# Two attention layers and two mixtures of experts: scores contracted over 32 rows a head, on row tiles of TensorE, in place of head-masked copies

**Trace summary.** How to read it: one execution, slowest core, us unless ns; L and a number is a source line. 1 busy time by engine, 2 the same in 40 slices (tenths; PEclk the granted TensorE clock), 3 DMA queues, 4 the chain that set the end, 5 groups by cost and what they waited for, 6 DMA issues and landing times. The chain is left out here.

```text
span 268.9 us, 4677 instructions; the slowest of 8 cores (266.5 to 268.9 us)
## 1 busy us (share of the span) xinstructions
PE 220.7 (82%) x1691; PEld 177.0 (66%) x1691; DVE 170.0 (63%) x520; ACT 130.0 (48%) x245; POOL 44.7 (17%) x67
## 2 busy tenths in 40 slices
PE   0389697999999998798999999999699925647791
PEld 0389343757766755476899999999678614427791
DVE  7986999899876297585551346564679153345225
ACT  2019400646677846447955676802146711405950
POOL 8920637550000031001000000000000610001000
PEclk9999955799999999979999999999869965555999
DMA  6910785520000002000110233722000000000000
GB/s 162 271 37 0 162 207 165 155 97 0 4 0 2 0 5 98 0 2 0 49 52 4 73 112 89 203 75 78 1 0 2 2 0 0 0 2 2 0 0 10
DMA packets 7390, 14.26 MB, mean 53 GB/s; under 512 B 883, under 2 KB 1736, under 8 KB 7368
## 3 DMA queue, kind: packets, MB, share of 16 engines
q1 hardware_dynamic: 7368, 13.97, 18.4%
HBM read 12.86 MB, written 0.07 MB: 48 GB/s over the span
## 5 line engine op out<-in xcount | busy, mean ns | idle before, releaser
L517 ACT ACTIVATE P<-ps_sc 128x1024 f32<-128x1024 f32 (+2 forms) x46 | 43.6, 986 | 36.5 <-PE ps_sc L694 36.3
L933 DVE TENSOR_REDUCE m_raw<-ps_ring 128x1 f32<-128x512 f32 (+1 forms) x96 | 52.0, 594 | 5.2 <-PE ps_ring L632 2.7
L527 ACT ACTIVATE P<-ps_sc,cols 128x256 f32<-128x256 f32 (+1 forms) x96 | 33.7, 449 | 22.8 <-PE ps_sc L796 19.4
L809 PE MATMUL ps_ring<-w,P 128*128 128x128 f32 x320 | 38.2, 275 | 0.0
L809 PEld LDWEIGHTS ps_ring<-w,P 128*128 128x128 f32 x320 | 36.9, 192 | 0.2
L632 PE MATMUL ps_ring<-k_m,q 128*128 128x512 f32 x64 | 28.9, 547 | 2.1 <-DMA k_m<-k_st 1.6
L1061 DVE SCALAR_TENSOR_TENSOR x<-ps_ring,comb,x 128x128 f32<-128x128 f32 x39 | 12.2, 347 | 28.9 <-PE ps_ring L809 27.4
L474 ACT ACTIVATE hi_part<-ps_ring,cols 128x256 fp32r<-128x256 f32 (+2 forms) x40 | 18.0, 524 | 20.5 <-PE ps_ring L581 10.0
L632 PEld LDWEIGHTS ps_ring<-k_m,q 128*128 128x128 f32 x64 | 13.7, 226 | 12.4 <-DVE m_raw L933 7.4
L724 PE MATMUL ps_o<-P,v_aug 128*32 128x256 f32 (+1 forms) x384 | 21.5, 349 | 0.2 <-ACT P L517 0.2
L694 PE MATMUL ps_sc<-q,k_m 128*128 128x256 f32 x128 | 21.2, 295 | 0.0
(11 more groups left out here) (149 smaller groups left out, 392.1 us busy)
## 6 DMA issues: line engine op xcount, KB each, us to landing
w<-in_w SPq DMA_DIRECT2D x24, 256.0 KB, 3.6
watt<-in_watt SPq DMA_DIRECT2D x4, 512.0 KB, 5.0
w_raw<-in_w SPq DMA_DIRECT2D x8, 256.0 KB, 3.5
k_m<-k_st SPq DMA_DIRECT2D x8, 128.0 KB, 2.5
rows<-in_rows SPq DMA_DIRECT2D x1, 896.0 KB, 8.7
watt<-in_watt SPq DMA_DIRECT2D x4, 128.0 KB, 4.7
w_raw<-in_mask SPq DMA_DIRECT2D x2, 256.0 KB, 8.7
x<-in_x SPq DMA_DIRECT2D x1, 256.0 KB, 3.1
```

What stands on the lines that cost most here:

```text
L517: act.activation(P[t % PRING][0:p, :, 0:w], ps_sc[t % 2][0:p, :, 0:w], ACT.Exp, scale=float(HD) ** -0.5, **hidden_keys).then_inc(wide_done, 1)
L527: ins = act.activation(dst, src, ACT.Gelu, bias=col(COL_B1 + (L * E + e) * NC + c))
L809: ins = pe.matmul(bank[:, i * 128:(i + 1) * 128], hidden(P[t % PRING], L, c)[:, i * 128:(i + 1) * 128], w, start=c == 0, stop=c == NC - 1)
L933: dve.tensor_reduce(m_raw[i % 2][:, t, g, j:j + 1], bank[:, 0:S if a == 0 else S // HALVES], AX.X, ALU.max).then_inc(bank_done, 1)
```

**Timings so far.**

- Time, median of 3 runs: 271.41 us (270.48 to 271.5)
- Span of the profiled execution: 268.9 us (slowest core; the eight lie between 266.5 and 268.9)
- Busy: TensorE, its weight loads: 220.7 us (82%), 177.0 us
- Busy: VectorE, ScalarE, GpSimd: 170.0 us (63%), 130.0 us, 44.7 us

**Reference program.**

```python
def mha(q_in, kv_in, w, causal=False):            # 16 heads, 8 features each
    q, k, v = heads(q_in @ wq + bq), heads(kv_in @ wk + bk), heads(kv_in @ wv + bv)
    s = einsum('bhqd,bhkd->bhqk', q, k) / sqrt(8)
    if causal: s = where(tril(ones), s, -inf)
    return merge(softmax(s) @ v) @ wo + bo
# layer 0, pre-norm
h = ln(x);  x = x + mha(h, h)
x = x + mha(ln(x), ln(ctx))
h = ln(x);  x = x + top2_moe(h)                   # exact gelu, gates = softmax of the two best logits
# layer 1, post-norm
x = ln(x + mha(x, x, causal=True))
x = ln(x + mha(x, ctx))
x = ln(x + top2_moe(x))
```

**Modification.** K is written straight to `k` (the staging copies, the eight DMAs and the zeroed memory are gone), context keys stay in `kc`, and q has the same layout in all attentions. Each score matmul contracts the 32 rows of one head, rows 32j to 32j+31 of both operands. In attention 2 the causal mask of the first key tile is added by an identity matmul as before; the masks of the later tiles become a 27th row of K (0 or −1e30, added by a one-row matmul in `kproj`) against a 1 in q. Its maxima are taken in 8 steps an item, each of two groups by 256 keys (before 16 of 256 keys), its units hold two heads by two groups by two key blocks, and its exponential has no bias. The maxima of attentions 1 and 3 are taken per head, 4 steps an item (before 4 and 2). `ORDER` loses the step `qzero` and has the new numbers of `max` steps.

```diff
 def n_max(a):
-    return {0: 2 * HT * GH, 1: 2 * HT, 2: 2 * HALVES * GH, 3: 2}[a]
+    return {0: 2 * HT * GH, 1: GH, 2: HALVES * GH, 3: GH}[a]
...
-    max 2 0 0 *10; max 2 0 1; mcols 2 0 0; max 2 0 1; mt 2 0 0; kproj 2 1 1; max 2 0 1 *2; unit 2 0 0 *2;
-    max 2 0 1 *6; wload *3; max 2 0 1 *2; mcols 2 0 1; cvproj 1; unit 2 0 0 *2; mt 2 0 1; vproj 2; ckproj 1;
+    max 2 0 0 *4; mcols 2 0 0; kproj 2 1 1; mt 2 0 0; max 2 0 1 *2; unit 2 0 0 *2;
+    max 2 0 1 *2; wload *3; mcols 2 0 1; cvproj 1; unit 2 0 0 *2; mt 2 0 1; vproj 2; ckproj 1;
...
-        q = [sb("q", [128, NG, S], f32r)] * 4
-        k_st = [sb(f"k_st{i}", [128, 2, S], f32r) for i in range(2)]
-        k_m = sb("k_m", [128, NG, GH, S], f32r)
-        k1 = k_m[:, :, 0, :]
-        q1_m = k_m[:, :, 1, :].rearrange("p g (j n) -> p g j n", j=GH)
+        q = sb("q", [128, NG, S], f32r)
+        k = sb("k", [128, NG, S], f32r)
         kc = [sb(f"kc{L}", [128, NG, SP], f32r) for L in range(2)]
-        kc_m = [sb(f"kc_m{L}", [128, NG, GH, SP], f32r) for L in range(2)]
...
-                    for j in range(GH):
-                        rj = slice(R * j, R * (j + 1))
-                        sp.dma_start(k_m[rj, 2 * gp:2 * gp + 2, j, :].bitcast(f32),
-                                     k_st[gp][rj, :, :].bitcast(f32)).then_inc(k_moved[gp], 16)
...
-            for g in range(NG):
-                pool.memset(k_m[:, g, :, :].bitcast(f32), 0.0).then_inc(zeros_ready, 1)
...
-                    pool.memset(k_m[:, :, 1, :].bitcast(f32), 0.0).then_inc(qzero_ready, 1)
...
-                        pool.tensor_scalar(kc_m[L][:, :, j, :], kc[L][:, :, :].bitcast(f32), col(COL_HEAD + j), None,
-                                           ALU.mult).then_inc(kcm_ready, 1)
...
+                    if a == 2:
+                        pe.wait_ge(masks_ready, 2)
+                        for g in range(2):
+                            ins = pe.matmul(bank[:, g * 256:(g + 1) * 256], hide_r[:, 0:128],
+                                            hide_r[:, 128 + kh * 256:128 + (kh + 1) * 256], start=False, stop=True,
+                                            skip_group_check=True)
...
-                            pe.matmul(bank[:, :], q[a][:, 2 * gp + g, q0 + t * 128:q0 + (t + 1) * 128],
-                                      k_m[:, 2 * gp + g, j, :], start=True, stop=True).then_inc(bank_written, 1)
+                        pe.matmul(bank[:, :], q[rj, 2 * gp + g, q0 + t * 128:q0 + (t + 1) * 128],
+                                  k[rj, 2 * gp + g, :], start=True, stop=True).then_inc(bank_written, 1)
...
-                            pe.matmul(bank[:, 0:256], ident_r[:, :], mask_r[:, ks], start=True, stop=False)
-                            pe.matmul(bank[:, 0:256], q1_m[:, 2 * gp + g, j, :], k1[:, 2 * gp + g, ks],
-                                      start=False, stop=True).then_inc(bank_written, 1)
+                        if kh == 0:
+                            own = mask_r[:, 0:1, :].to_broadcast([128, 2, 128])
+                            pe.matmul(bank[:, :].rearrange("p (g n) -> p g n", g=2)[:, :, 0:128], ident_r[:, :], own,
+                                      start=True, stop=False, skip_group_check=True)
+                        for g in range(2):
+                            ins = pe.matmul(bank[:, g * 256:(g + 1) * 256], q[rj, 2 * gp + g, 0:128],
+                                            k[rj, 2 * gp + g, kh * 256:(kh + 1) * 256], start=kh == 1 and g == 0,
+                                            stop=True, skip_group_check=True)
...
-                        pe.matmul(bank[:, 0:GH * SP], q[a][:, 2 * gp + g, q0 + t * 128:q0 + (t + 1) * 128],
-                                  kc_m[a // 2][:, 2 * gp + g, :, :], start=True, stop=True).then_inc(bank_written, 1)
+                        for t in range(q_tiles(a)):
+                            for g in range(2):
+                                c = (2 * t + g) * SP
+                                ins = pe.matmul(bank[:, c:c + SP], q[rj, 2 * gp + g, q0 + t * 128:q0 + (t + 1) * 128],
+                                                kc[a // 2][rj, 2 * gp + g, :], start=True, stop=True)
...
-                            ins = pe.matmul(sc[:, g, :], k1[:, 2 * gp + g, u * 128:(u + 1) * 128],
-                                            q1_m[:, 2 * gp + g, :, :], start=u > 0, stop=True)
+                            for b in range(2):
+                                for jj in range(2):
+                                    rj = slice(R * (2 * j2 + jj), R * (2 * j2 + jj + 1))
+                                    c = (2 * g + b) * 128
+                                    ins = pe.matmul(sc[:, jj, c:c + 128],
+                                                    k[rj, 2 * gp + g, (2 * kp + b) * 128:(2 * kp + b + 1) * 128],
+                                                    q[rj, 2 * gp + g, 0:128], start=kp == 1 and c == 0, stop=True,
+                                                    skip_group_check=True)
...
                             if a == 0:
-                                keys, p = k_m[:, g, j, kb * 128:(kb + 1) * 128], 128
+                                keys, p = k[rj, g, kb * 128:(kb + 1) * 128], 128
                             else:
-                                keys, p = kc_m[a // 2][:, g, j, 0:SE], SE
-                            ins = pe.matmul(sc[0:p, jj, i * nq:(i + 1) * nq], keys, q[a][:, g, qs], start=True, stop=True)
+                                keys, p = kc[a // 2][rj, g, 0:SE], SE
+                            ins = pe.matmul(sc[0:p, jj, i * nq:(i + 1) * nq], keys, q[rj, g, qs], start=True, stop=True)
...
-                    for r in [slice(0, 128)] if a != 2 else [slice(R * j, R * (j + 1)) for j in range(GH)]:
-                        dst = q[a][:, 2 * gp:2 * gp + 2, queries(a, h)] if a != 2 else \
-                            q1_m[r, 2 * gp:2 * gp + 2, r.start // R, :]
-                        ins = dve.tensor_tensor(dst, maxima[r, :, :], dst.bitcast(f32), ALU.add)
+                    dst = q[:, 2 * gp:2 * gp + 2, queries(a, h)]
+                    dve.tensor_tensor(dst, maxima, dst.bitcast(f32), ALU.add).then_inc(bank_done, 1)
```

More of the change, by code:

```diff
@@ L178, in build @@
         ident_r = sb("ident_r", [128, 128], f32r)
[L179 to L180 removed]
+        mask_raw = sb("mask_raw", [128, 2, 128])
+        mask_r = sb("mask_r", [128, 2, 128], f32r)
+        hide_raw = sb("hide_raw", [1, 128 + S])
+        hide_r = sb("hide_r", [1, 128 + S], f32r)
         cols = sb("cols", [128, NCOL])
@@ L331, in _ @@
             sp.dma_start(rows[:, :, :], rows_in.unsqueeze(0).to_broadcast([128, NROW, 128])).then_inc(rows_loaded, 16)
-            for i in range(2):
-                sp.dma_start(w_raw[i][:, :], mask_in[:, i, :]).then_inc(mask_loaded, 16)
+            sp.dma_start(mask_raw[:, :, :], mask_in).then_inc(mask_loaded, 16)
+            sp.dma_start(hide_raw[:, :], hide_in).then_inc(mask_loaded, 16)
             for part, c in enumerate((slice(0, W_V), slice(W_V, WATT))):
@@ L337, in _ @@
             for s in PLAN:
[L338 to L343, removed]
-                    for j in range(GH):
-                        rj = slice(R * j, R * (j + 1))
-                        sp.dma_start(k_m[rj, 2 * gp:2 * gp + 2, j, :].bitcast(f32),
-                                     k_st[gp][rj, :, :].bitcast(f32)).then_inc(k_moved[gp], 16)
-                elif s[0] == "wsplit":
+                if s[0] == "wsplit":
                     e = s[1]
-                    if e == 0:
-                        sp.wait_ge(masks_ready, 3)
                     if e >= RAW:
@@ L427, in _ @@
                     pool.wait_ge(mask_loaded, 32)
[L428 to L435, removed]
-                    pool.memset(k_m[:, :, 1, :].bitcast(f32), 0.0).then_inc(qzero_ready, 1)
[L437 to L442, removed]
-                        pool.tensor_scalar(kc_m[L][:, :, j, :], kc[L][:, :, :].bitcast(f32), col(COL_HEAD + j), None,
-                                           ALU.mult).then_inc(kcm_ready, 1)
+                    pool.tensor_copy(mask_r[:, :, :], mask_raw[:, :, :]).then_inc(masks_ready, 1)
+                    pool.tensor_copy(hide_r[:, :], hide_raw[:, :]).then_inc(masks_ready, 1)
                 elif s[0] == "turn" and s[1] == "moe":
@@ L511, in _ @@
                         wait_p_used(act, t)
[L512 to L516, removed]
                     act.activation(P[t % PRING][0:p, :, 0:w], ps_sc[t % 2][0:p, :, 0:w], ACT.Exp,
-                                   scale=float(HD) ** -0.5, **hidden_keys).then_inc(wide_done, 1)
+                                   scale=float(HD) ** -0.5).then_inc(wide_done, 1)
                 elif s[0] == "fc1":
@@ L581, in _ @@
                         ins = pe.matmul(bank[:, g * 256:(g + 1) * 256], watt[a][:, c:c + 128],
-                                        hT[:, kh * 256:(kh + 1) * 256], start=True, stop=True)
```

(92 more changed lines are left out.)

44 lines of the change are left out of this document (11 added, 33 removed).

**After the run.** Change in run time: +8.1%.

The changed kernel takes 293.1 us (median of 5 runs, 289.5 to 300.0) where the one before takes 271.4 us: the ratio is 1.081, 95% interval 1.077 to 1.086. The forecast was 260.2 us. The profile after has these spans and mean granted clocks by core; before, the eight cores lay between 266.5 and 268.9 us at clocks of 0.891 to 0.915.

The account below looks back on a forecast made before the run. The prediction took each of three places to be bounded differently: the start by VectorE's cast behind memsets, layer 0's maxima and layer 1's self-attention by VectorE. 271.4 − 6.5 − 0.5 − 4.7 + 0.5 = 260.2 us, range 254.5 to 265.5.

Parts of the forecast that it names:

- The start: Before the first transposes: without four GpSimd memsets, VectorE's cast ends near 4.2 us; 6.5 us gained, all on the path.
- The copies of K by DMA: Before the first reduction: removing them gains almost nothing, since VectorE is busy with projections until 31.24 us.
- Layer 0's self-attention: Layer 0's attention: VectorE's maxima stay at 0.60 us per reduction; overlapping row tiles worth 0 to 3 us, counted as 0.5.
- the sum: Whole kernel: 271.4 − 6.5 − 0.5 − 4.7 + 0.5 = 260.2 us.
- Layer 1's self-attention: VectorE chain from 191.5 to 207.4 us: fewer reductions and addition pieces, 5.2 us less, counted as 4.7 after latency.
- Layer 1's cross-attention: Layer 1's cross-attention: four short reductions where there were two, on the path, 0.5 us more.
- The other side: From 54 to 90 us: 32-row matmuls leave the clock at half, up to 18 us more, 278 us; slower given 0.05.

**Why the prediction was wrong.**

The main cause: score matmuls of 32 rows hold TensorE's clock up less than those of 128 rows did. A core stands 125 us at the half clock level in place of 48 (medians), and from attention 0 (the self-attention of layer 0) to attention 2 (that of layer 1) TensorE then sets the pace: VectorE's reductions of attention 0 wait up to 1.7 us at a time for its matmuls. With all score matmuls contracting 128 unmasked rows in the same order the kernel took 283.5 us and stood 80 us at the half level; with the same matmuls all on one tile of 32 rows it took 332.7 us and 201 us. In that last kernel TensorE ran 32-row matmuls back to back for 9.1 us, without one change of tile shape, at the half level throughout; with 128 rows the full level came back among the same matmuls.

The cores of one profile of the changed kernel show what the clock costs: 273.4 us at a mean clock of 0.817 and 291.5 us at 0.741. With two levels only, these are 100 and 151 us at the half level, so 18.1 us for 51, or 0.36 us for each. Against the slowest core before, the slowest core after is 22.2 us longer, summed over the stretches: the start gave 6.5 us, the experts of layer 0 took 4.4 us, and the four attentions took 24.3 us, with 142 us at the half level where there had been 49, or 0.26 us for each.

That the changed kernel would have taken the forecast 260.2 us at the clock of the one before is not shown. The shortest length of each stretch on any core of the changed kernel, with 30.2 us for attention 2 from a kernel with 40 more matmuls in its two waits for K, add up to 266.5 us; the stretches of the slowest core before add up to 266.9. The shortest stretches still hold some half clock (27 us in the first half of attention 0), so the price of the clock as a whole stays open.

Point by point:

- The start. Fewer memsets of GpSimd were to let VectorE's first cast end near 4.2 us; the warm-up matmuls behind it were to end near 11 us and so to bring the first transposes forward by 6.5 us, all on the path. The cast ended at 4.41 us, the warm-up at 10.58 us and the transposes came at 11.52 us in place of 17.98. The size is right, but the last step is not: the transposes waited for VectorE's `xhat`, behind context statistics that waited 2.37 us for their DMA. That the two fell within 1 us of each other is luck. The rest of the kernel lost the gain again.
- The copies of K by DMA were off the path. Right: the first reduction follows VectorE's last projection at once, before and after.
- Layer 0's self-attention was to gain 0.5 us from overlapping row tiles. The overlap is larger: eight matmuls of 256 columns take 0.53 us in place of 1.18 us. But the sum left the clock as it was, and this is the step that failed. The first half of attention 0 took 50.2 us on the best core (27 us at the half level) and 58.2 us on the worst (51), against 51.8 us before; the two halves of attention 1 went from 15.0 and 14.0 us to 19.4 and 18.1 us, with 16 us at the half level in each where there had been 2 and 1. With attention 0 alone put back to 128 rows its half level fell to 17 us and the kernel to 286.6 us, while attention 1 kept its loss.
- Layer 1's self-attention was to be 4.7 us shorter, as a chain of VectorE. VectorE's pieces shrank at least as forecast: four reductions in 2.48 us for eleven in 4.45, one addition of maxima in 0.42 us (forecast 0.7) for four in 1.72. The chain was no longer VectorE's, however, and this is the second step that failed. The stretch grew from 29.3 to 33.0 us (37.8 to 38.8 on three cores), since without the removed maxima TensorE idled 2.2 us waiting for K, lost the clock there, and ran the units at half of it. With TensorE kept busy in these two waits the stretch took 30.2 to 30.5 us on six cores and the kernel 288.7 us.
- The sum had no term for changes of tile shape. There are 124 in place of 62, at 0.10 to 0.20 us each at the full clock. The experts of layer 0, where the clock never fell, grew from 55.6 to 59.9 us. Of these 4.3 us, 1.3 are 3,072 more columns (1,024 of one-row matmuls of the mask, the rest of scores), which the sum left out too; with all score matmuls over 128 rows, the same columns and 15 changes fewer, the stretch took 57.0 us, so that 2.9 us go with the 15 changes, 0.19 us each.
- Layer 1's cross-attention was to lose 0.5 us by twice the number of short reductions; it lost 0.8 us.
- The other side was named: the half clock of the bare maxima lasting into the units, up to 18 us in one stretch and 278 us in all, given 5 chances in 100. The mechanism was the right one, but it was priced for attention 0 alone (5.1 us there, on the slowest core) and not for attention 1 and 2, and it got far too small a chance. The limit of 18 us was no limit either: a stretch of 36 us in which TensorE is busy for 35.6 can nearly double at half the clock, and with all score matmuls on one tile of 32 rows the first half of attention 0 alone took 77.5 us, 26.6 us more than over 128 rows.

How the 77 us of additional half level divide, as an estimate from different kernels: 45 went with 128 rows throughout (125 to 80 us), and 16 in attention 2 with TensorE kept busy (20.5 to 4.2 us there). The remaining 16 us were not traced to a cause; 7 of them lie in attention 1, whose halves kept 6 and 4 us with 128 rows where the kernel before has 2 and 1. No kernel was run that holds the clock up with 32 rows a matmul, which would measure the price of the clock alone.

**What to carry to other kernels.**

Before replacing full-height matmuls by row tiles, look at the granted clock by stretch: where TensorE stands at the half level already, or is just dense enough to leave it, 32 rows a matmul may keep it there, and the loss is paid in everything that TensorE sets the pace for, which was more than the overlap gave. Keep matmuls of one tile shape together, as every change of shape took 0.10 to 0.30 us here that no row of the profile shows by itself. And when work is taken from another engine's chain, ask which matmuls went with it and whether TensorE now idles where it did not.

**What was not expected of the hardware.**

- TensorE's busy column can be full while the clock stays at half: from 40 to 70 us with 32-row matmuls on one tile it was busy 10.00 of every 10 us at 0.50, and no change of shape lies between 38.42 and 47.67 us; with 128 rows, the same order and columns, the clock was 0.88, 1.00 and 1.00. Rows of zeros held the clock nearly like others: with 96 of K's 128 rows at zero the first half of attention 0 stood 15 us at the half level, with none 17.
- A change of tile shape cost 0.30 us at the half clock: an alternating pair of 512 and 256 columns started every 1.23 us for 0.64 us of columns.
- Eight cores that run the same program part ways: the half level began and ended at different times, and their spans lay 18 us apart (273.4 to 291.5 us), where before they lay within 2.4 us. The slowest of them is the time.
- Adding 40 matmuls that do nothing made the kernel 4.4 us faster.
